# Attention in slots: sums of exponentials by a scan of the turned exponentials, the slot read with the exponentials stationary, and its result turned back for the softmax

**Profiler page.** One profiled execution on the slowest core, in us unless ns is written; L12 is line 12 of the kernel. 1 busy time (PEld: TensorE's weight loads), 2 busy tenths in 40 slices (PEclk: granted clock), 3 DMA queues, 4 the chain that ended last, 5 costly groups with the idle time before them and its releaser, 6 DMA issues. The chain is left out here.

```text
span 3072.5 us, 46228 instructions
## 1 busy us (share of the span) xinstructions
PE 2628.7 (86%) x17372; PEld 2264.2 (74%) x17372; DVE 1642.5 (53%) x3218; ACT 909.8 (30%) x1950; POOL 1405.4 (46%) x1386
## 2 busy tenths in 40 slices
PE   5465499999999999999999999965555699796998
PEld 5354388888888888888888888854444577675787
DVE  5332256666666666666666666645221354364543
ACT  5222133333333333333333333334221232121322
POOL 2277545555555555555555555531676111142000
PEclk8688799999999999999999999965898799998999
DMA  6598500000000000000000000026896211111101
GB/s 228 158 246 223 120 8 15 8 8 15 15 8 8 15 15 8 10 13 15 8 11 12 15 8 11 4 84 189 214 219 144 82 62 48 31 59 48 35 28 35
DMA packets 211393, 190.57 MB, mean 62 GB/s; under 512 B 29200, under 2 KB 202224, under 8 KB 210672
## 3 DMA queue, kind: packets, MB, share of 16 engines
q1 hardware_dynamic: 182592, 140.29, 15.2%
q0 software_dynamic: 24576, 37.77, 6.7%
q10 hardware_dynamic: 4016, 9.70, 0.9%
HBM read 121.81 MB, written 65.88 MB: 61 GB/s over the span
## 5 line engine op out<-in xcount | busy, mean ns | idle before, releaser
L1006 DVE TENSOR_TENSOR a_at<-a_psB,causal 128x384 f32<-128x384 f32 x512 | 261.7, 553 | 235.4 <-PE a_psB L1144 226.6
L854 POOL TENSOR_SCALAR a_pick<-a_index,lut_row 128x258 f32<-128x258 int32 x240 | 279.7, 1165 | 24.4
L877 POOL TENSOR_TENSOR a_orstd<-a_ms,minus_half 128x8 f32<-128x8 f32 x64 | 106.8, 1669 | 284.5 <-DVE a_ms L1065 284.5
L601 PE MATMUL e_psX<-ident,e_xg 128*128 128x128 f32 x256 | 62.9, 333 | 182.7 <-DMA e_xg<-rows,slot_tok 182.3
L1032 DVE RECIPROCAL a_rz<-a_psC 128x512 f32<-128x512 f32 x64 | 214.2, 3348 | 0.0
L867 POOL TENSOR_TENSOR a_okn<-a_okn,a_mxs 128x512 f32<-128x512 f32 x64 | 67.0, 1047 | 318.0 <-DVE a_mxs L1039 318.0
L601 PEld LDWEIGHTS e_psX<-ident,e_xg 128*128 128x128 f32 x256 | 32.6, 161 | 230.2 <-DMA e_xg<-rows,slot_tok 225.1
L857 POOL TENSOR_TENSOR a_found<-a_found,a_pick 128x258 f32<-128x258 f32 x240 | 177.4, 739 | 20.0
L956 ACT ACTIVATE a_at<-a_psD 128x512 f32<-128x512 f32 x128 | 76.8, 600 | 369.1 <-PE a_psD L1179 361.0
L694 DVE TENSOR_TENSOR e_hT<-e_psH,e_sil 128x128 f32<-128x128 f32 x128 | 37.3, 291 | 273.4 <-ACT e_sil L662 273.4
L1513 DVE TENSOR_TENSOR f_hs<-f_psU,f_sil 128x512 f32<-128x512 f32 x96 | 66.2, 689 | 218.9 <-PE f_psU L1338 218.9
(11 more groups left out here) (267 smaller groups left out, 8662.5 us busy)
## 6 DMA issues: line engine op xcount, KB each, us to landing
e_wg<-in_L_ffn_w_gate SPq DMA_DIRECT2D x128, 128.0 KB, 3.5
e_wu<-in_L_ffn_w_up SPq DMA_DIRECT2D x128, 128.0 KB, 3.9
e_wd<-in_L_ffn_w_down SPq DMA_DIRECT2D x128, 128.0 KB, 4.4
rows<-r_row SPq DMA_DIRECT2D x32, 320.0 KB, 3.1
stream_b<-r_zeros SPq DMA_DIRECT2D x22, 384.0 KB, 4.7
stream_a<-r_xt SPq DMA_DIRECT2D x32, 256.0 KB, 4.3
r_xt<-in_L_attn_hidden_states SPq DMA_DIRECT2D x16, 256.0 KB, 4.1
a_xab<-stream_a SPq DMA_DIRECT2D x16, 256.0 KB, 2.8
```

The costliest lines, as they stand in the source:

```text
L601: nc.tensor.transpose(psX[u][:, c, :], xg[:, e % U, c * P:(c + 1) * P], cst["ident"][:, :]).then_inc(turned[u], 1)
L854: nc.gpsimd.tensor_scalar(pick[:, :, :], index[:, :, :], float(c), w["lut"][:, c:c + 1], ALU.is_equal, ALU.mult).then_inc(picked, 1)
L877: nc.gpsimd.tensor_tensor(out=flat(orstd[:, :, :]), in0=ms[:, :], in1=cst["minus_half"][:, 0:TT * HQ], op=ALU.pow).then_inc(orstd_ok, 1)
L1006: nc.vector.tensor_tensor(out=at[:, h, :], in0=psB[h % 2][:, 0:3 * P], in1=cst["causal"][:, :, :].rearrange("p a i -> p (a i)"), op=ALU.mu ...
```

**Starting point.**

- median of 3 runs: 3072.37 us (3071.24 to 3081.69)
- profiled execution, own time / span of its trace: 3074.16 us / 3072.5 us
- busy in the span: PE, PEld, DVE, ACT, POOL: 86%, 74%, 53%, 30%, 46%
- mean granted TensorE clock: 0.927 of full speed
- mask multiplies of the attention (L1006, 8 in each of 64 units): first starts at 392.7 us, last at 2015.3 us

**Reference program.**

```python
def _chunk_abc(q, k, v, s):
    z = jax.lax.cumlogsumexp(s, axis=2)
    g = jnp.exp(jnp.concatenate([z[:, :, :1], z[:, :, :-1]], axis=2) - z)
    p = jnp.exp(s - z)
    def step_k(hk, x):
        q_t, k_t, p_t, g_t = x
        hk = hk * g_t[:, :, None, :] + k_t[..., None] * p_t[:, :, None, :]
        return (hk, jnp.einsum('bhk,bhkm->bhm', q_t, hk))
    ...
    pvT = jax.nn.softmax(okT, axis=-1)
    def step_v(hv, x):
        pv_t, v_t, p_t, g_t = x
        hv = hv * g_t[..., None] + p_t[..., None] * v_t[:, :, None, :]
        return (hv, jnp.einsum('bhm,bhmv->bhv', pv_t, hv))
...
q, k, v = heads of hidden @ Wq, Wk, Wv      # widths 64, 64, 128
s = jnp.clip(heads of hidden @ Ws, -32, 32) # width 64
g = hidden @ Wg
o = o * rsqrt(mean(o * o) + EPS) * g_norm_weight * (g * sigmoid(g))
return o @ Wo
```

**Change tried.**

- `z_sums` (three 256-column float32 matmuls in a unit) and its bank are gone. The exponentials of the next unit are turned first (`turn_exps`), and VectorE takes the running sums of these by `tensor_tensor_scan` along time (`running_sum`, two of 256 columns), then the reciprocals (`invert`), in the turned layout.
- The slot read (`slots_read`) has the exponentials (128 x 64) stationary and `at` moving with 128 columns, where `at` was stationary (128 x 128) and 64 columns moved. There are still 12 matmuls; heads h and h+1 alternate and write partitions 0-63 and 64-127 of psC[0].
- The result, scaled by the reciprocals, is turned back by four transposes (`turn_back`, new). Maximum and subtraction read psC[1]; the subtraction goes from GpSimd to VectorE. The exponentials are turned by four transposes (`turn_weights`, in place of those of `pz`), and VectorE multiplies them by the reciprocals into `pzT`, in place of a GpSimd multiply and a ScalarE copy.
- The order of TensorE's program, the banks of projections and outputs (which now swap with each unit), and the place of the next stream's transposes are changed with it. Below, the projections' change of banks is left out, as are GpSimd's and ScalarE's loops.

```diff
-        rz = mem.sb("rz", [P, TT, HQ * M])
-        pz = rz
+        rz = mem.sb("rz", [P, NH, T])
         at = mem.sb("at", [P, HQ, 3 * P])
         bt = at
-        sq = at.rearrange("p h i -> p (h i)")[:, 0:TT * HQ * DV]
-        okn = mem.sb("okn", [P, TT * HQ, M])
+        sq = mem.sb("sq", [P, TT * HQ * DV])
+        okn = sq[:, 0:NH * T].rearrange("p (a t) -> p a t", a=NH)
+        ez = sq[:, NH * T:2 * NH * T].rearrange("p (s m) -> p s m", m=M)
...
-                    pool.wait_ge(mx_ok, n + 1)
-                    nc.gpsimd.tensor_tensor(out=okn[:, :, :], in0=okn[:, :, :], in1=over_slots(mxs), op=ALU.subtract).then_inc(sub_ok, 1)
-                    pool.wait_ge(pe_ok, n + 1)
-                    nc.gpsimd.tensor_tensor(out=pz[:, :, :].rearrange("p t (h m) -> p (t h) m", m=M), in0=okn[:, :, :],
-                                            in1=rz[:, :, :].rearrange("p t (h m) -> p (t h) m", m=M), op=ALU.mult).then_inc(pz_ok, 1)
                     if q == 1 and more:
                         add_stream(b + 1)
+                    look_up(b, range(4 * q, 4 * q + 4))
                     if q == 2 and more:
                         rstd_of_stream(b + 1)
-                    look_up(b, range(4 * q, 4 * q + 4))
+                    if q == 0:
+                        accumulator(b)
                     pool.wait_ge(ms_ok, n + 1)
...
-                    copy(lnT[:, 0, :, :].rearrange("p c t -> p (c t)"), psC[1], lnTh_ok)
+                    if b > 0:
+                        act.wait_ge(g_ps, TT * QPB * b)
...
+                def turned_exps(m):
+                    act.wait_ge(scan_ok, NH * m + NH)
+                    if m > 0:
+                        act.wait_ge(bt_ps, HQ * m)
+                    copy(flat(emT[:, :, :]), psC[1], et_ok)
...
+                def running_sum(m, a):
+
+                    dve.wait_ge(et_ps, m + 1)
+                    part = psC[1][:, a * T:(a + 1) * T]
+                    nc.vector.tensor_tensor_scan(rz[:, a, :], cst["causal"][:, 1, 0:1].to_broadcast([P, T]), part, 0.0, ALU.mult, ALU.add).then_inc(scan_ok, 1)
+
+                def invert(m, a):
+                    dve.wait_ge(scan_ok, NH * m + a + 1)
+                    nc.vector.reciprocal(rz[:, a, :], rz[:, a, :]).then_inc(rz_ok, 1)
+
+                def squares(n):
+                    dve.wait_ge(sq_ok, TT * n + TT)
+                    nc.vector.reduce_sum(ss[:, :], sq.rearrange("p (s v) -> p s v", v=DV), axis=AX.X).then_inc(ss_ok, 1)
+                    dve.wait_ge(ss_ok, n + 1)
+                    dve.wait_ge(es_ok, n + 1)
+                    nc.vector.scalar_tensor_tensor(out=ms[:, :], in0=ss[:, :], scalar=4.0 / DV, in1=es[:, :],
+                                                   op0=ALU.mult, op1=ALU.add).then_inc(ms_ok, 1)
...
                 for n in range(N):
                     b, q = divmod(n, QPB)
                     ahead = n + 1 < N
-                    if q == QPB - 1 and ahead:
-                        low_of_stream(b + 1)
-                    dve.wait_ge(z_ps, n + 1)
-                    nc.vector.reciprocal(flat(rz[:, :, :]), psC[0]).then_inc(rz_ok, 1)
                     dve.wait_ge(ok_ps, n + 1)
-                    dve.wait_ge(rz_ok, n + 1)
-                    if n > 0:
-                        dve.wait_ge(pz_ok, n)
-                    nc.vector.tensor_tensor(out=flat(okn[:, :, :]), in0=psA[1], in1=flat(rz[:, :, :]), op=ALU.mult).then_inc(okn_ok, 1)
-                    dve.wait_ge(okn_ok, n + 1)
-                    nc.vector.reduce_max(mxs[:, :], okn[:, :, :], axis=AX.X).then_inc(mx_ok, 1)
-                    if n > 0:
-                        low_of_output(n - 1)
+                    dve.wait_ge(rz_ok, NH * n + NH)
+                    nc.vector.tensor_tensor(out=flat(okn), in0=psC[0], in1=flat(rz[:, :, :]), op=ALU.mult).then_inc(okn_ok, 1)
+                    if ahead:
+                        clip(n + 1)
+                    dve.wait_ge(okb_ps, n + 1)
+                    nc.vector.reduce_max(mxs[:, :], psC[1].rearrange("p (s m) -> p s m", m=M), axis=AX.X).then_inc(mx_ok, 1)
+                    dve.wait_ge(mx_ok, n + 1)
+                    nc.vector.tensor_tensor(out=ez, in0=psC[1].rearrange("p (s m) -> p s m", m=M), in1=over_slots(mxs),
+                                            op=ALU.subtract).then_inc(sub_ok, 1)
                     dve.wait_ge(pe_ok, n + 1)
-                    nc.vector.reduce_sum(sm[:, :], okn[:, :, :], axis=AX.X).then_inc(sm_ok, 1)
+                    nc.vector.reduce_sum(sm[:, :], ez, axis=AX.X).then_inc(sm_ok, 1)
                     dve.wait_ge(sm_ok, n + 1)
                     nc.vector.scalar_tensor_tensor(out=es[:, :], in0=sm[:, :], scalar=4.0 * EPS, in1=sm[:, :],
                                                    op0=ALU.mult, op1=ALU.mult).then_inc(es_ok, 1)
                     if q == 2 and b + 1 < B:
                         moments_of_stream(b + 1)
+                    dve.wait_ge(ezt_ps, n + 1)
+                    nc.vector.tensor_tensor(out=flat(pzT[:, :, :]), in0=psC[0], in1=flat(rz[:, :, :]), op=ALU.mult).then_inc(pzt_ok, 1)
                     if n > 0:
-                        add_output(n - 1)
+                        low_of_output(n - 1)
+                    masked(n, (0, 1), bt_ps, bt_ok)
+                    if ahead:
+                        dve.wait_ge(pzt_ok, n + 1)
+                        running_sum(n + 1, 0)
+                    masked(n, (2, 3), bt_ps, bt_ok)
+                    if ahead:
+                        running_sum(n + 1, 1)
+                        invert(n + 1, 0)
+                    if n > 0:
+                        add_output(n - 1, (n + 1) % 2)
+                    if ahead:
+                        invert(n + 1, 1)
                     if q == 2 and b + 1 < B:
                         normalise_stream(b + 1)
-                    masked(n, range(HQ), bt_ps, bt_ok)
                     dve.wait_ge(ov_ps, n + 1)
                     dve.wait_ge(tg_ok, TT * n + TT)
                     gated_output(n, 1)
                     dve.wait_ge(sq_ok, TT * n + 1)
                     gated_output(n, 0)
                     if ahead:
-                        clip(n + 1)
-                    dve.wait_ge(sq_ok, TT * n + TT)
-                    nc.vector.reduce_sum(ss[:, :], sq.rearrange("p (s v) -> p s v", v=DV), axis=AX.X).then_inc(ss_ok, 1)
-                    dve.wait_ge(ss_ok, n + 1)
-                    dve.wait_ge(es_ok, n + 1)
-                    nc.vector.scalar_tensor_tensor(out=ms[:, :], in0=ss[:, :], scalar=4.0 / DV, in1=es[:, :],
-                                                   op0=ALU.mult, op1=ALU.add).then_inc(ms_ok, 1)
-                    if ahead:
                         masked(n + 1, (0, 1), at_ps, at_ok)
-                        gate(n + 1)
+                        gate(n + 1, 0)
+                        if (n + 1) % QPB == QPB - 1 and n + 2 < N:
+                            low_of_stream((n + 1) // QPB + 1)
+                        gate(n + 1, 1)
                         masked(n + 1, (2, 3), at_ps, at_ok)
+                    squares(n)
                 low_of_output(N - 1)
...
-                def z_sums(m):
-
-                    pe.wait_ge(em_ok, m + 1)
-                    if m > 0:
-                        pe.wait_ge(rz_ok, m)
-                    nc.tensor.matmul(psC[0][:, 0:HQ * M], tri, em[:, 0, :], start=True, stop=True)
-                    nc.tensor.matmul(psC[0][:, HQ * M:2 * HQ * M], ones, em[:, 0, :], start=True, stop=False)
-                    nc.tensor.matmul(psC[0][:, HQ * M:2 * HQ * M], tri, em[:, 1, :], start=False, stop=True).then_inc(z_ps, 1)
-
-                def over_j(dst, lhs, rhs, h):
-
-                    nc.tensor.matmul(dst(0, h), lhs[:, h, 0:P], rhs(0, h), start=True, stop=True)
-                    nc.tensor.matmul(dst(1, h), lhs[:, h, P:2 * P], rhs(0, h), start=True, stop=False)
-                    return nc.tensor.matmul(dst(1, h), lhs[:, h, 2 * P:3 * P], rhs(1, h), start=False, stop=True)
+                def slots_read(n):
+
+                    if n > 0:
+                        pe.wait_ge(pzt_ok, n)
+                    for a in range(NH):
+                        pe.wait_ge(at_ok, HQ * n + 2 * a + 2)
+                        for i, (t, j) in enumerate(((0, 0), (1, 0), (1, 1))):
+                            for h in (2 * a, 2 * a + 1):
+                                r = (h % 2) * M
+                                mm = nc.tensor.matmul(psC[0][r:r + M, a * T + t * P:a * T + (t + 1) * P], em[:, j, h * M:(h + 1) * M],
+                                                      at[:, h, i * P:(i + 1) * P], start=(j == 0), stop=(j == t))
+                    mm.then_inc(ok_ps, 1)
+
+                def turn_back(n):
+                    pe.wait_ge(okn_ok, n + 1)
+                    pe.wait_ge(et_ok, n + 1)
+                    for t in range(TT):
+                        for a in range(NH):
```

(150 more changed lines are left out.)

98 lines of the change are left out of this document (41 added, 57 removed).

**After the run.** New time over old: 0.967, so faster.

The kernel after takes 2973.96 us (2972.3 to 2979.44, 4 runs); the ratio to the kernel before is 0.967, 95% interval 0.9652 to 0.9689: 3.3% or some 100 us less. The profiled execution has a span of 2973.5 us. A fourth run of the kernel before took 5155.27 us, far outside the others, and stands in none of these figures.

The account below looks back on a forecast made before the run. TensorE was taken to bound the attention. From 3072 us, savings and waits gave 3020 without the overlap and 2947 with it, held somewhat likelier; predicted 2955 us, 2930 to 3030 in 8 of 10 cases.

Parts of the forecast that it names:

- The bound: Attention: TensorE, busy 1198.73 of 1200 us, sets the time; what its program loses per unit comes off unless another engine takes over.
- the sums' 1.50 us: Sums over time on TensorE: their removal takes 1.50 us off each unit.
- The overlap of the column halves: Slot read: if heads writing different column halves overlap, 2.72 us falls to about 1.4; held somewhat likelier than not.
- The premise that a product is no cheaper alone: Slot read: 128 columns move instead of 64, so one of the 12 matmuls, 0.23 us each, gets no cheaper alone.
- Three terms: TensorE per unit: sums, slot read and four added transposes (0.45 us); about -2.35 us with overlap, -1.05 without.
- the case with the overlap: Whole kernel if column halves overlap: 3072 - 150 + 25 = 2947 us; without the overlap 3020 us.
- 15 to 25 us for waits: Attention: waits of 0.2 to 0.4 us a unit, some at each sequence's turn, 15 to 25 us in all.
- The way to a slower kernel: VectorE's chain holds each unit for 2 us, reads not overlapping: 3133 us; slower by over 0.5% given 0.06.
- the 19.7 that were forecast: VectorE's busy time per unit: from 17.0 to 19.7 us of about 23 to 24, close behind TensorE.
- the 2.7 us of the forecast: VectorE's gain per unit: two multiplies or subtractions of 0.69 us and two scans of 0.68 us, 2.7 us.

**Why the prediction was right, and which term of it was missing.**

**The bound.** It was said that TensorE sets the attention's time, so that what its program loses comes off. It was busy 1198.73 of 1200 us before and 1192.39 after. The statement holds only because the change also moved a product. With the sums taken out of the kernel before and nothing else changed, 3068.98 us were measured, ratio 0.9973: 8 us of the 95 us that they cost. They had covered the time in which VectorE masks the key-query products of heads 0 and 1 and frees their two banks, and with them gone TensorE waited 1.16 us there. That is 74 of the 95 us; another 10 went to three short falls of the granted clock from 1.00 to 0.50 in that run, which the kernel before doesn't have. With a gate product moved into that place the same kernel took 3035.68 us, some 43 us less than the kernel before: in VectorE's old order more than half of the 95 us would still have been lost. In the kernel after, with the gate product put back ahead of the pairs, it took 3030.72 us, and the wait of 1.16 us was back. The prediction counted the sums' 1.50 us as pure gain without asking what they covered. It came out since the new order has the gate product between the pairs: for the prediction this was luck, as nothing in it rests on that place.

**The overlap of the column halves.** It was left open, as somewhat likelier than not, whether products that write different halves of the array's columns overlap: a slot read of 2.7 us without it, 1.4 with it. Measured: 1.46 us a unit, from 2.72. With all heads in one half, one after the other, it took 2.77 us, and the kernel 3052.26 us instead of 2973.96. The premise that a product is no cheaper alone with 64 stationary and 128 moving columns held: 2.77 us for 12 products, 0.23 each. That is the largest part of the result that a run isolates: 78 us by that pair of medians, 74 by the ratios to the kernel before. The Trainium skill, TensorEngine Tiling (Array Packing), Tiling Modes, Key Properties, says that tiles run their weight loads and matmuls in parallel, and under Performance Considerations gives the swap of operands made here for a moving side of 64 columns, with a factor of two. The trace agrees nearly: 2.77 to 1.46 us is a factor of 1.9.

**The sum.** Three terms were forecast as -2.35 us a unit with the overlap (sums -1.50, slot read -1.3, four transposes +0.45). They measured -1.50, -1.26 and +0.36, -2.40 in all, 154 us over 64 units.

**What was missing.** 2947 us was given for the case with the overlap, and 2974 was measured. The same products of a unit cost 0.61 us more in their new order, 39 us in 64 units, and the prediction had no term for that. It had 15 to 25 us for waits; 9.4 us of them show, where the projection of the values waits for the low part of the next sequence (15 times), and the turn of a sequence became 5 us dearer in all. So the attention took 154 - 39 - 5 = 110 us less. By the medians the kernel took 98 us less, by the spans of the two traces 99; there the rest is the later start of the attention, 11.3 us, ahead of the changed code. That the forecast of 2955 us came within 19 us is in part luck: what was allowed for waits and did not show as waits stood in for some of a cost that was not named.

The distances of starts show where the 0.61 us lie. 0.34 us stand right behind the pairs of key-query products, which use only 64 rows of the array: the output product took 2.96 us there and 2.83 behind the queries, the gate product 1.60 there and 1.49 behind the slots' projection, and half of the values 1.60, where the other half took 1.50. Cutting the values in two cost another 0.12 us (1.50 + 1.60 against 2.88 in one run, the 0.10 behind the pair taken off). The transposes of the softmax weights took 0.44 us, now ahead of other transposes, where they took 0.36 ahead of a split product, and the value read took 2.77 us ahead of such a pair and 2.71 ahead of the slots' projection. A unit has four such pairs before and after; what changed is which products stand beside them. The sums stood between two: their outer products took 0.54 and 0.52 us and the middle one 0.43, so about 0.20 of their 1.50 us was the cost of these neighbours, and it passed to whatever took their place. In the kernel before without the sums, with the gate product moved between the pairs, the slots' projection took 1.61 us ahead of a pair and 1.53 ahead of the gate product, the same operands and no wait. The Trainium skill, TensorEngine Tiling (Array Packing), Tiling Modes, Key Properties, says that changing the tiling mode drains TensorE. The trace agrees beside the 64-row products, with 0.08 to 0.13 us. Behind the slot read, whose products use 64 columns, the slots' projection took 1.54 us, and 1.53 behind full products before, so no such cost shows there. That the change of shape is the cause is read from these distances and was not isolated by a run. A change between split and full float32 operands is not the cause: with three more such changes each way in a unit the kernel took 2967.05 us, and the two interleaved steps 5.70 us against 5.73.

**The way to a slower kernel**, VectorE's longer chain holding every unit, did not come. VectorE is busy 18.7 us a unit (946.14/1200 of the mean of 23.77) after 17.0 (801.67/1200 of the mean of 25.49), less than the 19.7 that were forecast. The two scans, the subtraction and the multiply cost the 2.7 us of the forecast. VectorE's small product of the softmax sums (128 x 8) fell from 638 to 247 ns, and the remaining 0.6 us are open. TensorE had other products to do at nearly every link of the chain: apart from the 9.4 us above, 2.4 us of its waits show.

**The main cause of the measured outcome**, then: TensorE was the bound, and its program per unit shrank by 1.79 us (25.30 to 23.51), of which the overlap of the column halves in the slot read is 1.26 us (the kernel takes 78 us more with all heads in one half), and the sums given to VectorE are 1.50 us, which come off only with the gate product in their place (57 us when only that move is undone), less 0.36 us for the transposes and 0.61 us for the dearer neighbourhood.

**What to carry to other kernels.**

Before counting the removal of work from the busiest engine as gain, look at what starts right behind it and which bank that needs: work between two users of one bank may be the cover of a hand-over, and then it must be replaced by other work, not only removed. Where a product has 64 columns on its moving side, make that side the stationary one and let neighbours in the program write different halves of the partitions; keep them close, since the gain comes from the pair and not from the size. When the order of products changes, allow about 0.1 us for a product that comes to stand beside 64-row products (0.08 to 0.13 us here), and look at what the removed ones paid for the same place.

**What the runs showed of the hardware that was not expected.**

- Two float32 products of 128 x 64 stationary and 128 moving columns in different column halves take 0.24 us together (1.46 us for 6 such pairs), in the same half 0.46 (2.77 us). Three of one half followed by three of the other still take 1.73 us in place of 2.77, so strict alternation is not needed for most of it.
- A full float32 product of 128 x 128 stationary costs 0.23 us with 64 moving columns (2.72 us for 12) and nearly as much with 128 (2.59 to 2.77 us for the value read's 12, by its neighbours).
- The hand-over of two banks from TensorE to VectorE and back, for two masks of 550 ns each, stops TensorE for 1.16 us when it has nothing else to do, even with VectorE idle beforehand.
- A split product behind a full float32 one starts its second record 0.20 us after the first instead of 0.12, and the full one ahead is shorter by as much: the changes of operand kind cost nothing in sum (5.70 us with seven of them, 5.73 with one).
- With the sums left out of the kernel before, TensorE waits 1.16 us in each unit, and the granted clock fell three times from 1.00 to 0.50; each fall made its unit 3.2 us longer. With a wait of the same length in every unit, in the kernel after with its gate product put back, it did not fall.
